# A gated mixture kernel on one Trainium2 core: a bias addition, a pair of token transposes, the end of the load stage and the last walk weights moved

**Profile.** How to read it: one execution, slowest core, us unless ns; L and a number is a source line. 1 busy time by engine, 2 the same in 40 slices (tenths; PEclk the granted TensorE clock), 3 DMA queues, 4 the chain that set the end, 5 groups by cost and what they waited for, 6 DMA issues and landing times.

```text
span 285.3 us, 4190 instructions
## 1 busy us (share of the span) xinstructions
PE 230.8 (81%) x1284; PEld 139.5 (49%) x1284; DVE 190.0 (67%) x923; ACT 145.8 (51%) x301; POOL 34.7 (12%) x35
## 2 busy tenths in 40 slices
PE   7899977988777579300059999999999899999995
PEld 7566645444342246200039984533444685555554
DVE  7599899999999978888887966931222815211124
ACT  6776857658656473000022847885556374444330
POOL 7699940000010000000000000000000000000000
PEclk9999999799999999855559999999999999999999
DMA  5999708000000017000000000000000000430001
GB/s 150 241 224 236 183 6 288 1 1 2 0 1 1 0 37 260 1 0 0 1 0 3 2 2 0 0 0 2 0 0 0 3 1 0 147 113 2 0 0 32
DMA packets 19204, 13.86 MB, mean 49 GB/s; under 512 B 1893, under 2 KB 17006, under 8 KB 19182
## 3 DMA queue, kind: packets, MB, share of 16 engines
q1 hardware_dynamic: 19182, 13.60, 17.4%
HBM read 13.35 MB, written 0.24 MB: 48 GB/s over the span
## 4 chain that ended last, share of the span: by engine, by line
PE 52%; DVE 38%; issue 4%; SPq 2%; DMA 2%; ACT 1%; DVEq 0%; ACTq 0%
DVE region_w L1249 10%; PE ps L1060 7%; PE ps L1070 7%; DVE xsq_s L1286 7%; PE ps L949 5%; PE ps L960 5%; DVE xsq_s L1278 5%; PE ps L880 4%; DVE xsq_s L1277 4%; PE ps L754 3%; DVE region_w L1241 3%; PE ps L740 3%; DVE region_x L1244 3%; PE ps L765 2%; DVE region_x L1233 2%
## 5 line engine op out<-in xcount | busy, mean ns | idle before, releaser
L706 ACT ACTIVATE region_x<-ps,b_t 128x448 f32<-128x448 f32 x32 | 19.8, 634 | 21.5 <-PE ps L1060 19.2
L479 POOL TENSOR_TENSOR region_x<-ctx_n 100x1280 f32<-100x1280 f32 x12 | 27.9, 2322 | 4.7 <-DVE bb_n L1189 3.3
L869 PE MATMUL ps<-keys_x,ones 128*100 128x344 f32 x4 | 2.6, 802 | 29.6 <-ACT keys_x L624 29.6
L673 ACT ACTIVATE region_x<-ps,d_inv 128x512 f32<-128x512 f32 x32 | 19.4, 688 | 13.3 <-PE ps L949 13.3
L1428 DVE SCALAR_TENSOR_TENSOR region_d<-ps,b_t,region_d 128x448 f32<-128x448 f32 x7 | 4.8, 684 | 28.0 <-PE ps L1070 27.9
L1249 DVE TENSOR_TENSOR_SCAN region_w<-region_x,region_w 128x100 f32<-128x100 f32 x50 | 21.3, 426 | 2.5
L1060 PE MATMUL ps<-xt_s,region_x 128*128 128x448 f32 x56 | 22.3, 541 | 0.0
L1286 DVE CUSTOM_DVE_ANT_0 xsq_s<-xsq_s,region_x 128x101 f32<-128x101 f32 x70 | 18.6, 265 | 5.6 <-ACT region_x L590 1.7
L1070 PE MATMUL ps<-region_x,region_w 128*128 128x448 f32 x56 | 22.2, 539 | 0.0
L577 ACT ACTIVATE region_x<-region_x,tiny 128x500 bf16<-128x500 bf16 (+2 forms) x15 | 10.2, 683 | 22.2 <-DVE region_x L1233 22.2
L1196 DVE TENSOR_REDUCE aa_n<-region_x 100x10 f32<-100x1280 f32 x12 | 17.8, 1485 | 5.0 <-POOL region_x L479 5.0
(11 more groups left out here) (206 smaller groups left out, 490.0 us busy)
## 6 DMA issues: line engine op xcount, KB each, us to landing
ctx_n<-in_ctx_dram SPq DMA_DIRECT2D x24, 240.0 KB
region_x<-in_L_ffn_W_dram SPq DMA_DIRECT2D x1, 2048.0 KB, 9.1
region_d<-wt_rows SPq DMA_DIRECT2D x8, 224.0 KB, 5.5
w_s<-in_L_ffn_w_dram SPq DMA_DIRECT2D x2, 256.0 KB, 4.5
ctx_n<-in_ctx_dram SPq DMA_DIRECT2D x24, 10.0 KB
se_n<-n_L_ffn_slot_embeds_dram SPq DMA_DIRECT2D x1, 256.0 KB, 4.6
x_s<-in_x_dram SPq DMA_DIRECT2D x2, 112.0 KB
out_dram<-x_s SPq DMA_DIRECT2D x4, 56.0 KB
```

Source lines behind the costliest of these rows:

```text
L479: g.tensor_tensor(squares[0:N, u % 2, :, :, :], rows, rows, ALU.mult).then_inc(sq_up, 1)
L673: a.activation(h_s[:, n % NHR, :], bank(H_BANKS[n % 4]), ACT.Gelu, scale=d_inv[:, k, 2 * t + h:2 * t + h + 1]).then_inc(h_up, 1)
L706: a.activation(tokens(ht_s[:, e % 2, q, :]), bank(hidden_bank(n))[:, 0:B * S].rearrange("p (b s) -> p b s", b=B), ACT.Gelu, bias=b1_t[:, n ...
```

**Timings so far.**

| What | Value |
|---|---|
| median of 3 runs | 287.62 us (287.6, 287.62, 288.45) |
| the profiled execution's own time | 287.29 us |
| its span | 285.3 us |
| granted TensorE clock, mean | 0.94 |
| busy: TensorE, VectorE, ScalarE, GpSimd | 81%, 67%, 51%, 12% |
| chain that ended last, by engine | TensorE 52%, VectorE 38%, issue 4% |
| load stage | 0 to 42.6 us |
| wave steps 1 to 69 | 42.65 to 102.75 us |
| walk, from its first weighing step | from 105.13 us |
| first expert's first half, TensorE | from 229.74 us |

**Task.**

```python
# x: 8 x 56 x 128, ctx: 8 x 1500 x 128, 8 experts of 128 -> 512 -> 128, top 2
def align(ctx_b, xn_b):                  # dynamic time warping
    D = pairwise(ctx_b, xn_b)            # |a|^2 + |b|^2 - 2ab, square root
    R = dtw_cost(D)                      # r = d + min(up, left, diagonal)
    path = backtrack(R)
    return sum over the path of its tokens
x = x + tanh(g_xattn[0]) * vmap(align)(ctx, layernorm(x))
x = x + tanh(g_ffn[0]) * soft_mixture(layernorm(x))          # slots, dispatch, combine
x = x + tanh(g_xattn[1]) * (layernorm(x) @ Wa.T + mean(ctx) @ Wb.T + b)
gates = (layernorm(x) @ gate_w + gate_b) / temperature       # top 2, softmax
x = x + tanh(g_ffn[1]) * sum_e w_e * (gelu(layernorm(x) @ W1[e] + b1[e]) @ W2[e] + b2[e])
```

**Patch.** In the load stage, unit 6 is squared by ScalarE (two Square passes) in place of GpSimd. From unit 8 on VectorE sums the squares of unit u before it stores the products of unit u - 2, the first wave step goes ahead of the stores of units 10 and 11, and unit 11's products are turned in PSUM banks 0 and 1, without a wait for the stores of unit 10. At the end of the wave the last two spans cover four steps and one step, where they covered three and two. The last step's weights no longer go through `exits` and `weighed`: TensorE adds ramp and side in one bank, ScalarE makes a tie row, and VectorE subtracts, compares and joins the two. The slots' scales are taken in walk steps 4 and 5, not in step 0. Ahead of the experts, ScalarE takes the roots of the late token tiles before it copies the early ones out; TensorE transposes the late tiles before the last quarter of the first half, and one group of warming matmuls is gone. VectorE adds the eighth expert's bias before it weighs the seventh's output.

```diff
+    SQ_SIDE = 6
-    SPANS = [...] + [(STEPS - DG, STEPS - 2), (STEPS - 2, STEPS)]
+    SPANS = [...] + [(STEPS - DG, STEPS - 1), (STEPS - 1, STEPS)]
+        last_gap = xsq_s[:, 4 * R:4 * R + N]
+        def turn_bank(u, k):
+            return k if u == UN - 1 else 5 + k
+        LAST_BANK = Z_BANKS[(NSP - 1) % 2]
...
# GpSimd
             for u in range(UN):
+                if u == SQ_SIDE:
+                    continue
...
# ScalarE
+            def squares_side(h):
+                t, q = unit(SQ_SIDE)
+                act.wait_ge(ctx_part[SQ_SIDE], 64)
+                act.wait_ge(aa_pool, SQ_SIDE - 1)
+                a.activation(squares[0:N, SQ_SIDE % 2, h, :, :], ctx_v[0:N, 2 * q + h, TC * t:TC * t + TC, :],
+                             ACT.Square).then_inc(sq_side, 1)
...
                     rows_out(u - 1)
+                if u == SQ_SIDE:
+                    squares_side(0)
+                    squares_side(1)
...
                     a.activation(rows, rows, ACT.Sign, bias=tiny[:, 0:1]).then_inc(sign_up, 1)
+                    if m == NSP - 1:
+                        act.wait_ge(sign_up, NSP)
+                        a.activation(up_r[:, ring(s0), :], side_r[:, ring(s0), :], ACT.Relu, scale=-TIE).then_inc(tie_up, 1)
-                if 0 <= n - EXIT_LAG < NSP:
+                if 0 <= n - EXIT_LAG < NSP - 1:
...
-                if 0 <= n - WEIGH_LAG < NSP:
+                if 0 <= n - WEIGH_LAG < NSP - 1:
...
             normalised(1)
+            roots(4, 2, 4)
             tiles_out(4, PAIR_BANKS[0], 0, 2)
-            roots(4, 2, 4)
             normalised(2)
...
# TensorE
-                    if u >= 1:
+                    if 1 <= u < UN - 1:
                         pe.wait_ge(prod_up, 2 * (u - 1) + k + 1)
...
+            def last_weights():
+                pe.wait_ge(exit_up, NSP - 2)
+                T.matmul(bank(LAST_BANK)[:, 0:N], scaled_i[:, 0, :], ramp[:, :], start=True, stop=False)
+                pe.wait_ge(sign_up, NSP)
+                T.matmul(bank(LAST_BANK)[:, 0:N], scaled_i[:, 3, :], side_r[:, ring(STEPS - 1), :],
+                         start=False, stop=True).then_inc(last_ps, 1)
...
-                if 0 <= n - EXIT_LAG < NSP:
+                if 0 <= n - EXIT_LAG < NSP - 1:
                     exits(n - EXIT_LAG)
-                if 0 <= n - WEIGH_LAG < NSP:
+                if n - EXIT_LAG == NSP - 2:
+                    last_weights()
+                if 0 <= n - WEIGH_LAG < NSP - 1:
                     weighed(n - WEIGH_LAG)
...
                     if h == 1:
                         last.then_inc(eh_ps, 1)
-            for h in range(2):
-                transpose_tokens(4, 2 * h)
-                transpose_tokens(4, 2 * h + 1)
-                keep_warm(NORM_WARM[1], 4)
-                first_hidden(h)
+                    elif q == Q - 2:
+                        transpose_tokens(4, 2)
+                        transpose_tokens(4, 3)
+            transpose_tokens(4, 0)
+            transpose_tokens(4, 1)
+            keep_warm(NORM_WARM[1], 4)
+            first_hidden(0)
+            first_hidden(1)
...
# VectorE
+                if s == STEPS - 1:
+                    ring_free(s)
+                    side(s)
                 v.tensor_tensor(least(s, s + 1)[:, 0, :], cost[:, s, 1:R], cost[:, s, 0:N], ALU.min).then_inc(wave_m, 1)
...
             for u in range(UN + 2):
+                if SQ_SIDE + 2 <= u < UN:
+                    add_squares(u)
                 if u >= 2:
                     store_products(u - 2)
-                if u < UN:
+                if u < SQ_SIDE + 2:
                     add_squares(u)
-                if u == UN:
-                    dve.wait_ge(prod_ps, UN)
+                if u == UN - 1:
                     wave_step(0)
...
+            v.tensor_tensor(last_gap, cost[:, STEPS, 0:N], least(STEPS - 1, STEPS)[:, 0, :], ALU.subtract).then_inc(last_z, 1)
+            dve.wait_ge(tie_up, 1)
+            dve.wait_ge(last_z, 1)
+            v.tensor_tensor(last_gap, last_gap, up_r[:, ring(STEPS - 1), :], ALU.is_lt).then_inc(last_z, 1)
...
                 if i == 0:
-                    slot_scales()
+                    dve.wait_ge(last_ps, 1)
+                    v.scalar_tensor_tensor(move_w[:, s, 1:R], last_gap, AWAY, bank(LAST_BANK)[:, 0:N],
+                                           ALU.mult, ALU.add).then_inc(last_w, 1)
+                    dve.wait_ge(last_w, 1)
...
             for e in range(E - 1):
+                if e == E - 2:
+                    dve.wait_ge(wt_in[E - 1], 16)
+                    dve.wait_ge(acc_up, E - 3)
+                    v.scalar_tensor_tensor(tokens(acc_t), wt_b[:, E - 1, :]..., b2_t[:, E - 1:E],
+                                           tokens(acc_t), ALU.mult, ALU.add).then_inc(acc_up, 1)
                 dve.wait_ge(eo_ps, e + 1)
...
-            dve.wait_ge(wt_in[E - 1], 16)
-            dve.wait_ge(acc_up, E - 2)
-            v.scalar_tensor_tensor(tokens(acc_t), wt_b[:, E - 1, :]..., b2_t[:, E - 1:E],
-                                   tokens(acc_t), ALU.mult, ALU.add).then_inc(acc_up, 1)
```

More of the change, by code:

```diff
@@ L67, in gated_stack @@
     EARLY_AT = 7
+    SQ_SIDE = 6
     assert DG * EARLY <= 2 * TC and DG <= TC
     ND = len(DSPANS)
-    SPANS = [(DG * n, DG * n + DG) for n in range(STEPS // DG - 1)] + [(STEPS - DG, STEPS - 2), (STEPS - 2, STEPS)]
+    SPANS = [(DG * n, DG * n + DG) for n in range(STEPS // DG - 1)] + [(STEPS - DG, STEPS - 1), (STEPS - 1, STEPS)]
     NSP = len(SPANS)
@@ L74, in gated_stack @@
     SLOTS_AT = 7
+    NORMS_AT = 4
     EXIT = 16384.0
     TIE = 2.0 ** -60
+    AWAY = -32768.0
     RING = 6
@@ L266, in gated_stack @@
         own_side = sem("own_side")
+        last_z = sem("last_z")
+        last_w = sem("last_w")
+        tie_up = sem("tie_up")
+        last_ps = sem("last_ps")
         scaled_i_up = sem("scaled_i_up")
@@ L320, in gated_stack @@
         sq_up = sem("sq_up")
+        sq_side = sem("sq_side")
         under_up = sem("under_up")
@@ L367, in diagonal @@
                            ap=[list(base.ap[0]), [LPB * STEPS, 2], [STEPS + 1, c1 - c0], [1, S]])
-        CT_BANKS, PROD_BANKS, TURN_BANKS = (0, 1, 2), (3, 4), (5, 6)
+        CT_BANKS, PROD_BANKS = (0, 1, 2), (3, 4)
+        def turn_bank(u, k):
+            return k if u == UN - 1 else 5 + k
         SMALL_ALL = 16 * 9
@@ L423, in _ @@
             sp.wait_ge(gap_up, STEPS)
-            sp.wait_ge(exit_ps, NSP)
+            sp.wait_ge(exit_ps, NSP - 1)
+            sp.wait_ge(last_z, 1)
             sp.dma_start(ew2_s, eW2.rearrange("e (q p) d -> p e q d", p=P)).then_inc(ew2_in, 16)
@@ L467, in _ @@
                    allow_small_or_imprecise_dtypes=True).then_inc(pads2, 1)
+            squared = 0
             for u in range(UN):
+                if u == SQ_SIDE:
+                    continue
                 t, q = unit(u)
@@ L473, in _ @@
                     pool.wait_ge(bb_up, TT)
-                if u >= 1:
-                    pool.wait_ge(sq_up, u)
+                if squared >= 1:
+                    pool.wait_ge(sq_up, squared)
                 if u >= 2:
@@ L479, in _ @@
                 g.tensor_tensor(squares[0:N, u % 2, :, :, :], rows, rows, ALU.mult).then_inc(sq_up, 1)
+                squared += 1
             pool.wait_ge(dist_ps, ND)
@@ L761, in turned @@
                 for k, (c0, c1) in enumerate(TURNED):
-                    if u >= 1:
+                    if 1 <= u < UN - 1:
                         pe.wait_ge(prod_up, 2 * (u - 1) + k + 1)
                     for c in range(c0, c1):
-                        last = T.transpose(bank(TURN_BANKS[k])[0:N, (c - c0) * TP:(c - c0 + 1) * TP],
+                        last = T.transpose(bank(turn_bank(u, k))[0:N, (c - c0) * TP:(c - c0 + 1) * TP],
                                            rows_s[0:TP, u % 2, c * N:(c + 1) * N], ident[0:TP, 0:TP])
@@ L850, in _ @@
                     weights_by_feature()
-                if 0 <= n - EXIT_LAG < NSP:
+                if 0 <= n - EXIT_LAG < NSP - 1:
                     exits(n - EXIT_LAG)
-                if 0 <= n - WEIGH_LAG < NSP:
+                if n - EXIT_LAG == NSP - 2:
+                    last_weights()
+                if 0 <= n - WEIGH_LAG < NSP - 1:
                     weighed(n - WEIGH_LAG)
             slots_by_feature()
-            pe.wait_ge(exit_up, NSP)
+            pe.wait_ge(exit_up, NSP - 1)
             T.matmul(bank(3)[:, 0:D], center[:, :], wc_t[:, 0, :], start=True, stop=True).then_inc(means_ps, 1)
@@ L1194, in add_squares, with by_batch @@
                 t, q = unit(u)
-                dve.wait_ge(sq_up, u + 1)
+                if u == SQ_SIDE:
+                    dve.wait_ge(sq_side, 2)
+                else:
+                    dve.wait_ge(sq_up, u + 1 if u < SQ_SIDE else u)
                 v.tensor_reduce(aa_v[0:N, 2 * q:2 * q + 2, 1 + TC * t:1 + TC * t + TC], squares[0:N, u % 2, :, :, :],
                                 AX.X, ALU.add).then_inc(aa_pool, 1)
```

(45 more changed lines are left out.)

**Outcome.** The edit saved 0.62% of the run time.

| | before | after |
|---|---|---|
| median | 287.82 us (4 runs, 287.60 to 288.45) | 286.12 us (4 runs, 285.97 to 286.48) |
| ratio, 95% interval | | 0.9938, 0.9925 to 0.9951 |
| profiled execution's own time | 287.29 us | 286.48 us |
| its span | 285.3 us | 284.7 us |
| time outside the span | 1.99 us | 1.78 us |

The kernel became 1.7 us faster, 0.6%. The two profiled executions show less of it, 0.81 us, because they are not alike: that of before is quicker than any of its timed runs, and that of after is the slowest of its four.

A forecast was written before the change was run, and what follows sets the result against it. It took four places on the path as setting the end: load stage (-0.2 us), wave end (+0.15, ScalarE's queue the limit), first expert (-0.4) and end (-0.5). Sum about -0.9 us: 286.7 us, range 285.8 to 287.6.

The forecast's parts named there:

- The bias addition: End of the expert stage: TensorE waits 0.53 us for this 0.68 us addition; moved into VectorE's idle time, gain 0.5 us.
- The late token tiles: First expert: transposes one quarter earlier, roots in ScalarE's idle time; second pair's copy near 231.45, not 231.84: gain 0.4 us.
- The load stage: GpSimd, one 2.43 us squaring fewer, ends near 37.6 us; about 0.75 us goes back for a store; net gain 0.2 us.
- The wave's new end: Wave end: first walk step again near 105.1 us, second near 105.9 against 105.81; nothing gained, 0.1 to 0.2 us lost.
- ScalarE's two Square passes: Slower case: these (1.3 us) and longer signs stall load loop and second walk step, over 1 us each: 288.6 us; slower 0.08.
- -0.2 + 0.15 - 0.4 - 0.5, about -0.9 us: Whole kernel: load stage, wave end, first expert and end summed, giving 286.7 us.

**Why the prediction had the direction and half of the size.**

The forecast was 0.9 us less (286.7 us, range 285.8 to 287.6); measured were 1.7 us less (286.12 us). The main cause of the measured outcome is the expert stage: with its two edits alone the kernel is 1.2 us faster (ratio 0.9958, 0.9945 to 0.9971), and with the bias addition alone 0.6 us (ratio 0.9979, 0.9970 to 0.9988).

- *The bias addition stood between the last expert's work on VectorE and TensorE's transposes of the sums, and moving it gives 0.5 us.* Right in the mechanism, low in the size. Alone it gave 0.6 us, and TensorE's wait of 0.53 us is gone from the trace. From the eighth expert's first matmuls to the transposes it is 1.79 us in place of 2.48 us, that is 0.69 us less; the end of a matmul row is modelled, and without a wait the transposes begin 0.16 us before it. VectorE had been idle for 4.67 us just before the seventh expert's output, so the addition cost nothing where it went.
- *The late token tiles come 0.4 us earlier.* Right. From the start of the first expert's first half to the copy of the late tiles it was 2.10 us before, and 1.72 us after.
- *The load stage gains 0.2 us: GpSimd, with one unit less, ends near 37.6 us although it waits for VectorE's buffers, and 0.75 us goes back for a store behind the last reduction.* Right in the mechanism and in the net, not in GpSimd's end. GpSimd waits 1.69 us and ends at 38.20 us, not at 37.6; behind the start of the last reduction 0.71 us goes back (4.58 us to the wave's second step, 3.87 us before). So that step comes no earlier by the trace (42.81 us, against 42.65 to 43.06 us in the traces without this part). But TensorE's units ran later too, behind the landing of their rows, and counted from its last unit the stage is 0.3 us shorter (6.86 us, against 7.15 to 7.51 us). The part alone is 0.6 to 1.3 us faster, and the rest of that lies elsewhere.
- *The wave's new end gains nothing and loses 0.1 to 0.2 us at the second walk step.* Right: the second step waits 0.17 us, and from the wave's second step to the last keys it is 111.23 us against 111.10 to 111.23 us. The part alone has a ratio of 0.9993 (0.9984 to 1.0001), with the 0.27 us told below in it.
- *ScalarE's two Square passes could stall TensorE's load loop.* They did not: they took 1.35 us together, and TensorE's units follow each other as before, mostly every 2.5 us.

The step that failed is the sum, "-0.2 + 0.15 - 0.4 - 0.5, about -0.9 us": it had the bias addition at 0.5 us where it was 0.69 us, and it held only the places that the edit names. Two terms were missing. The first is a wait of ScalarE ahead of its copy of the turned tokens for the second attention, 0.59 us before the change and 0.32 us after: 0.27 us. It was 0.32 us in every trace whose ScalarE program had been changed further up, also with two unread copies added at the start, and stayed 0.59 us where that part of the program was as before. It is on the path: from ScalarE's copies behind the late keys to the first expert it is 74.85 to 74.86 us in the four traces with 0.32 us and 75.12 to 75.13 us in the four with 0.59 us. The second is 0.2 us outside the span, only in the two kernels with the new load stage; what it is, no trace shows. With these the terms are 0.69, 0.38, 0.3, 0.27 and 0.2 us less, and 0.1 to 0.2 us more at the wave's end: 1.6 to 1.7 us, as measured (interval 1.4 to 2.2 us). The parts' ratios multiplied (0.9958, 0.9967, 0.9993) give 0.9918, lower than the 0.9938 measured; the 0.27 us is in two of the parts and can be won only once, which is half of the difference, and the other half is within the intervals.

Why the pair of traces shows only half of the gain is seen in two places. The profiled execution of the kernel before was quick: it reached the wave's second step at 42.65 us, where the five other traces with the same load stage have 43.00 to 43.06 us. And in the profiled execution after the change TensorE took up the last keys 0.64 us after VectorE had them, because its clock had come back only between 152 and 154 us; ScalarE's copies behind them started 1.37 us after VectorE's row, against 0.86 to 0.87 us in the six traces with an earlier return. That is 0.5 us. Together it is 0.9 us, what the pair lacks (0.81 us of 1.7 us).

Whether the change brings the late return is not settled. It stands in two traces, after the full change and with only the load stage changed, and both have the new load stage; with only the wave's end changed the clock was back by 150 us. Against it speaks that two more executions after the change have a span of 284.2 us, 0.5 us under the profiled one, which fits an earlier return there.

**What to carry to other kernels.**

Look at what stands between the last producer's end and the transposes or sums that wait for it, and move whatever doesn't need that producer into the idle time before it: 0.68 us of addition moved so was worth 0.6 to 0.7 us. Before calling a part of a change useful, run it alone and find its gain in the stage that it touches; the load stage's part was worth 0.6 us or more and showed 0.3 us of it there. Read a stage's length from an event inside it, not from the start of the span, when the landing of loads moves the whole stage: only so was that 0.3 us seen. And compare more than one execution where loads land or an engine's clock returns ahead of the critical work: one pair of traces hid half of this result.

**What the runs showed of the hardware.**

ScalarE's wait ahead of one copy changes with what stands further up in its program: it was 0.59 us in four traces and 0.32 us in four others, and two unread copies 219 us earlier were enough to change it. Whether their number or their place decides it, the runs do not separate. The Trainium skill, Runtime: NRT & Kernel Launch, section Instruction fetch mechanics, says that an engine streams its program in blocks and that crossing a block's end is mostly hidden; whether the 0.27 us is such a crossing no run here shows.

TensorE's granted clock fell to 0.50, the 1.2 GHz level, in the walk in every trace, and came back at different moments after TensorE took up work at 146.1 to 146.7 us: in the stretch from 150 to 152 us it was 1.00 with only the wave's end changed, 0.75 with only the slot scales moved and 0.50 after the full change. The late return cost 0.5 us in that last execution. The Trainium skill, TensorE: Matmul & The Clock Gate, section Part 1: The HAM clock gate, states that this moment differs from run to run of one kernel. The traces are of different kernels and cannot show that alone; over 44 executions of the kernel before, the mean granted clock was 0.909 to 0.946, which fits it.
